# Attention stage written out tile by tile, routing in batches of eight tiles, mask and rotation in fewer instructions

### What is the reference?

```python
# B = 4 sequences of S = 2048 tokens, width 256, float32; token ids below 28
x = layernorm(concat(emb[ids], window3_mean(pca[ids]) @ proj_w + proj_b) @ fus_w + fus_b)
x = layernorm(x)
# linear attention, 16 heads of 16, state advanced in chunks of 64 tokens
h = rmsnorm(x) * s1
q, k = (elu(rope(heads(h @ W + b))) + 1 for W, b in ((Wq, bq), (Wk, bk)))
v, g = heads(h @ Wv + bv), sigmoid(heads(h @ Wg + bg))
for each chunk:                      # S, Z carried along a sequence
    S += k_c.T @ v_c;  Z += k_c.sum(0)
    out_c = g_c * (q_c @ S) / (q_c @ Z + 1e-6)
x1 = x + out @ Wo + bo
# 8 experts, top 2 of a softmax, capacity 1280 rows for each expert
probs = softmax(rmsnorm(x1) * s2 @ router_W + router_b)
top_p, top_i = top_k(probs, 2);  top_p /= top_p.sum(-1)
x2 = x1 + sum over chosen experts (while below capacity) of top_p * expert(rmsnorm(x1) * s2)
# then a soft mixture: 64 experts of 32 slots, dispatch and combine softmaxes over all tokens
```

### Which lines change?

All 80 steps of the attention stage are written out; the loops, and the semaphore increments that served as fences, go. Routing is done for eight tiles at once (the last two batches hold four), its parts spread over the steps 5 to 11 after the batch's last tile, with the scatters of a batch in the steps from 11 on; the ring of normed rows holds 16 tiles in place of 4. The logits are copied out of PSUM for each pair of tiles. The running ranks within a batch come from accumulated products on TensorE, one with the triangle and one with ones for each tile. The right side of the state product is 136 columns wide in place of 129, so that one instruction masks state and sums. The rotary table holds cosine, minus sine and sine; the rotation takes two products and one addition. Adding epsilon to the variances moves from VectorE to GpSimd, the division by D moves into the scale of ScalarE's squares, and the two products with the reciprocals become one. Small further edits take a semaphore of the combine stage out for a step counter and a fence out of the dispatch stage.

```diff
-K_DVE = 118
+ROUTE = 8
+ROUTED = [(8 * b, 8) for b in range(7)] + [(56, 4), (60, 4)]
...
-    return np.concatenate([np.cos(ang), np.sin(ang)], axis=1).astype(np.float32)
+    return np.concatenate([np.cos(ang), -np.sin(ang), np.sin(ang)], axis=1).astype(np.float32)
...
-        v1 = sb("v1", [P, 2, DH, P + 1])
+        v1 = sb("v1", [P, 2, DH, BDW])
...
-        xr = sb("xr", [P, 4, D])
+        xr = sb("xr", [P, XR, D])
...
-        def supersteps(eng, step, st=None, per_quad=0, before_batch=None):
...
-            def run(q, at, base):
-                if st is not None:
-                    st.base, st.n = base, 0
-                for u in range(4):
-                    step(at + u, (3 + u) % 4)
...
+        def supersteps(step, before_sequence=None):
+            for i in range(NT + XR):
+                if before_sequence is not None and i >= 3 and i - 3 in (TPB, 2 * TPB, 3 * TPB):
+                    before_sequence((i - 3) // TPB)
...
+        LOGITS, CHOICE, SECOND, PICKED, RANKED, PLACED, GATES, SCATTER = 5, 6, 7, 8, 9, 10, 11, 11
+        def batch_at(i, stage):
+            for b, (t, n) in enumerate(ROUTED):
+                if t + n + stage == i:
+                    return b
+            return None
...
                 for h in range(DH):
-                    mm = pe.matmul(p_kv[:, h * (P + 1):(h + 1) * (P + 1)],
+                    mm = pe.matmul(p_kv[:, h * BDW:(h + 1) * BDW],
...
+                if batch_at(i, PICKED) is not None:
+                    bt = batch_at(i, PICKED)
+                    n = ROUTED[bt][1]
+                    pe.wait_ge(S["picked"], bt + 1)
+                    wait(pe, S["norm1"], min(a + 1, NT))
+                    wait(pe, S["lcopy"], pairs_until(a))
+                    o, end = D + 2 * N_EXP, D + 2 * N_EXP + (n + 1) * N_EXP
+                    pe.matmul(p_tok[:, o:end], tri_b[:], picked[:, 0:n + 1, :].rearrange("p a b -> p (a b)"), start=True, stop=True, skip_group_check=True)
+                    for v in range(1, n + 1):
+                        mm = pe.matmul(p_tok[:, o + v * N_EXP:end], ones_b[:], picked[:, 0:n + 1 - v, :].rearrange("p a b -> p (a b)"),
+                                       start=False, stop=True, skip_group_check=True)
+                    mm.then_inc(S["rank_ps"], 1)
...
+                if batch_at(i, CHOICE) is not None:
+                    bt = batch_at(i, CHOICE)
+                    n = ROUTED[bt][1]
+                    act.wait_ge(S["lread"], bt + 1)
+                    act.activation(ex_r[:, 0:n], lg[:, 0:n], ACT.Exp).then_inc(S["ex_r"], 1)
...
-            def norm(rs, nb, mv, ve, pp, done):
+            def norm(rs, nb, mv, pp, done):
                 c = slice(pp, pp + 1)
-                pst.link(rsqrt(rs[:, c], ve[:, c]))
-                pst.link(pool.tensor_tensor(mr[:], mv[:, pp, 0:1], rs[:, c], ALU.mult))
-                pool.tensor_tensor(nb[:, c], mr[:], minus[:], ALU.mult).then_inc(S[done], 1)
+                pst.link(pool.tensor_scalar(ve[:], mv[:, pp, 1:2], EPS, None, ALU.add))
+                pst.link(rsqrt(rs[:, c], ve[:]))
+                pool.tensor_scalar(nb[:, c], mv[:, pp, 0:1], rs[:, c], -1.0, ALU.mult, ALU.mult).then_inc(S[done], 1)
...
+                for bt, (t0, n) in enumerate(ROUTED):
+                    v = i - (t0 + n + SCATTER)
+                    if not 0 <= v < n:
+                        continue
                     if v == 0:
-                        pool.wait_ge(S["rows"], pairs(e - 2))
-                        pst.fence()
-                    slot = (u - 8) % 4
+                        pool.wait_ge(S["rows"], bt + 1)
+                    t = t0 + v
                     for k in range(TOP):
-                        pool.indirect_dma_start(xd_dram, bass.IndirectOffsetOnAxis(ap=srow[:, slot // 2, k, v:v + 1], axis=0),
-                                                xr[:, slot, :], None, bounds_check=N_SLOT - 1,
-                                                oob_is_err=False).then_inc(scattered[slot], 16)
+                        pool.indirect_dma_start(xd_dram, bass.IndirectOffsetOnAxis(ap=srow[:, bt % 2, k, v:v + 1], axis=0),
+                                                xr[:, t % XR, :], None, bounds_check=N_SLOT - 1,
+                                                oob_is_err=False).then_inc(scattered[t % SC], 16)
...
-                    v = p_kv[:, 0:DH * (P + 1)].rearrange("p (h n) -> p h n", h=DH)
+                    v = p_kv[:, 0:DH * BDW].rearrange("p (h n) -> p h n", h=DH)
                     m = cst[:, C_BD:C_BD + BDW].rearrange("p (a n) -> p a n", a=1)
-                    dve.tensor_tensor(bd[:, ch, :, 0:P], v[:, :, 0:P], m[:, :, 0:P].broadcast_to([P, DH, P]), ALU.mult)
-                    dve.tensor_tensor(bd[:, ch, :, P:BDW], v[:, :, P:P + 1].broadcast_to([P, DH, HPH]),
-                                      m[:, :, P:BDW].broadcast_to([P, DH, HPH]), ALU.mult).then_inc(S["bd"], 1)
-                def statistics(src, stt, mv, ve, pp, done):
-                    st.fence()
+                    dve.tensor_tensor(bd[:, ch], v, m.broadcast_to([P, DH, BDW]), ALU.mult).then_inc(S["bd"], 1)
+                def statistics(src, stt, mv, pp, done):
                     st.link(dve.bn_stats(stt[:], src))
-                    st.fence()
-                    st.link(dve.bn_aggr(mv[:, pp, :], stt[:]))
-                    dve.tensor_scalar(ve[:, pp:pp + 1], mv[:, pp, 1:2], EPS, None, ALU.add).then_inc(S[done], 1)
+                    dve.bn_aggr(mv[:, pp, :], stt[:]).then_inc(S[done], 1)
...
+                if batch_at(i, GATES) is not None:
+                    route_gates(batch_at(i, GATES))
+                if batch_at(i, PLACED) is not None:
+                    route_rows(batch_at(i, PLACED))
+                if batch_at(i, RANKED) is not None:
+                    route_ranks(batch_at(i, RANKED))
+                if pair_at(i) is not None:
+                    route_logits(pair_at(i))
+                if batch_at(i, LOGITS) is not None:
+                    route_shift(batch_at(i, LOGITS))
+                if batch_at(i, CHOICE) is not None:
+                    route_first(batch_at(i, CHOICE))
+                if batch_at(i, SECOND) is not None:
+                    route_second(batch_at(i, SECOND))
+                if batch_at(i, PICKED) is not None:
+                    route_picked(batch_at(i, PICKED))
...
-                    cos, sin = tab[:, :, 0:HALF], tab[:, :, HALF:2 * HALF]
+                    G = 2 * HEADS
+                    cos = tab[:, :, 0:HALF].broadcast_to([P, 2 * G, HALF])
+                    sin = tab[:, :, HALF:3 * HALF].rearrange("p a (h i) -> p a h i", h=2).broadcast_to([P, G, 2, HALF])
                     src = p_qk[:].rearrange("p (g h i) -> p g h i", h=2, i=HALF)
-                    dst = rb_[:].rearrange("p (g h i) -> p g h i", h=2, i=HALF)
-                    G = 2 * HEADS
                     st.did(dve.tensor_tensor(ra[:].rearrange("p (g i) -> p g i", i=HALF), p_qk[:].rearrange("p (g i) -> p g i", i=HALF),
-                                             cos.broadcast_to([P, 2 * G, HALF]), ALU.mult))
-                    st.did(dve.tensor_tensor(dst[:, :, 0, :], src[:, :, 1, :], sin.broadcast_to([P, G, HALF]), ALU.mult))
-                    dve.tensor_tensor(dst[:, :, 1, :], src[:, :, 0, :], sin.broadcast_to([P, G, HALF]), ALU.mult).then_inc(S["rope_read"], 1)
+                                             cos, ALU.mult))
+                    dve.tensor_tensor(rb_[:].rearrange("p (g h i) -> p g h i", h=2, i=HALF), src[:, :, ::-1, :], sin, ALU.mult
+                                      ).then_inc(S["rope_read"], 1)
                     st.sync()
                     dve.wait_ge(S["rope_read"], b + 1)
-                    av = ra[:].rearrange("p (g h i) -> p g h i", h=2, i=HALF)
-                    ov = rp[:].rearrange("p (g h i) -> p g h i", h=2, i=HALF)
                     wait(dve, S["mn"], b)
                     wait(dve, S["ph"], b)
-                    dve.tensor_tensor(ov[:, :, 0, :], av[:, :, 0, :], dst[:, :, 0, :], ALU.subtract).then_inc(S["rp"], 1)
-                    dve.tensor_tensor(ov[:, :, 1, :], av[:, :, 1, :], dst[:, :, 1, :], ALU.add).then_inc(S["rp"], 1)
+                    dve.tensor_tensor(rp[:], ra[:], rb_[:], ALU.add).then_inc(S["rp"], 1)
...
-                    for h in range(DH):
-                        st.did(dve.tensor_tensor(avg[:, h * P:(h + 1) * P].rearrange("p (g i) -> p g i", i=DK),
-                                                 nv[:, h, 0:P].rearrange("p (g i) -> p g i", i=DK),
-                                                 rdn[:, h, :].rearrange("p (g a) -> p g a", a=1).broadcast_to([P, HPH, DK]), ALU.mult))
+                    st.link(dve.reciprocal(rdn[:], dn[:]))
+                    st.did(dve.tensor_tensor(avg[:].rearrange("p (h g i) -> p h g i", h=DH, i=DK),
+                                             nv[:, :, 0:P].rearrange("p h (g i) -> p h g i", i=DK),
```

(102 more changed lines are left out.)

213 lines of the change are left out of this document (62 added, 151 removed).

### What does the profiler show before the change?

The page is one execution under the profiler, slowest core; times in us unless marked ns, Lnnn a source line. Parts: engine busy times, 40 slices in busy tenths (PEclk is TensorE's granted clock), DMA queues, the critical chain, the costliest instruction groups (busy, mean ns, idle before and its releaser), DMA issues. The chain is left out here.

```text
span 3026.0 us, 47958 instructions
## 1 busy us (share of the span) xinstructions
PE 2626.6 (87%) x14830; PEld 2069.1 (68%) x14830; DVE 2241.0 (74%) x4853; ACT 1193.7 (39%) x2339; POOL 1526.8 (50%) x1757
## 2 busy tenths in 40 slices
PE   0788887888883999999289999999999579999999
PEld 0566665666663999999255555555556259999999
DVE  6677777777774665665289999999997467777775
ACT  0454444444542333333133333333333135555554
POOL 0465665555653222121256676667665125555556
PEclk9778778777776999999689999999999779999999
DMA  8000000000002223221222233233222663344341
GB/s 234 4 25 24 17 16 12 10 12 10 7 4 81 72 76 101 78 73 39 61 89 103 101 101 104 95 101 106 98 96 83 201 205 133 129 144 140 128 138 57
DMA packets 169014, 250.25 MB, mean 83 GB/s; under 512 B 33812, under 2 KB 83506, under 8 KB 168282
## 3 DMA queue, kind: packets, MB, share of 16 engines
q1 hardware_dynamic: 142904, 201.62, 20.2%
q0 software_dynamic: 15488, 35.49, 4.0%
q10 hardware_dynamic: 10402, 10.49, 1.0%
HBM read 140.77 MB, written 115.34 MB: 85 GB/s over the span
## 5 line engine op out<-in xcount | busy, mean ns | idle before, releaser
L1278 PE MATMUL disp_a<-disp_w,disp_xn 128*128 128x512 f32 x1024 | 461.6, 593 | 3.8 <-DVE slots_acc L1441 2.2
L1748 POOL TENSOR_TENSOR comb_c_lo<-comb_cc,comb_c_hi 128x512 fp32r<-128x512 f32 x256 | 330.4, 1294 | 250.8 <-ACT comb_c_hi L1725 238.7
L1315 ACT ACTIVATE disp_w<-disp_w 128x1024 f32<-128x1024 f32 x128 | 135.6, 1059 | 535.7 <-DVE disp_w L1418 535.7
L1278 PEld LDWEIGHTS disp_a<-disp_w,disp_xn 128*128 128x128 f32 x1024 | 193.3, 189 | 202.4 <-issue 181.7
L1701 PE MATMUL comb_y<-all_hi,comb_c_hi 128*128 128x256 f32 x1024 | 297.6, 291 | 3.9 <-POOL comb_c_lo L1748 3.9
L1701 PE MATMUL comb_y<-all_hi,comb_c_lo 128*128 128x256 f32 x1024 | 290.1, 283 | 0.0
L1701 PE MATMUL comb_y<-all_lo,comb_c_hi 128*128 128x256 f32 x1024 | 289.9, 283 | 0.0
L1346 POOL TENSOR_TENSOR disp_halves<-disp_w 128x512 f32<-128x512 f32 x128 | 165.5, 1293 | 195.7 <-ACT disp_w L1315 195.1
L1737 ACT ACTIVATE comb_e<-comb_l 128x512 f32<-128x512 f32 x256 | 153.0, 598 | 263.2 <-PE comb_l L1685 262.7
L130 PE MATMUL disp_l<-all_hi,disp_xT_hi 128*128 128x512 f32 x512 | 238.5, 466 | 16.0 <-ACT disp_lb L1317 15.9
L1351 POOL TENSOR_TENSOR disp_w<-disp_w,disp_ru 128x1024 f32<-128x1024 f32 x128 | 248.8, 1944 | 5.4 <-DVE disp_ru L1429 5.4
(11 more groups left out here) (270 smaller groups left out, 7708.5 us busy)
## 6 DMA issues: line engine op xcount, KB each, us to landing
scratch_logits<-disp_lb SPq DMA_DIRECT2D x128, 512.0 KB, 2.7
comb_lt<-scratch_logits SPq DMA_DIRECT2D x64, 1024.0 KB, 5.1
moe_raw<-L_attn_W SPq DMA_DIRECT2D x16, 1024.0 KB, 6.7
sexp_ew<-L_ffn_expert_w SPq DMA_DIRECT2D x64, 256.0 KB, 3.8
scratch_dispatched<-att_zero ACTq DMA_DIRECT2D x10, 1024.0 KB
moe_xrow<-scratch_dispatched SPq DMA_DIRECT2D x40, 256.0 KB, 4.2
scratch_expert_rows<-moe_y POOLq DMA_DIRECT2D x40, 256.0 KB, 3.1
out<-all_res SPq DMA_DIRECT2D x16, 512.0 KB, 6.8
```

The source lines that it names most:

```text
L1278: mm = pe.matmul(p_a[bank % 3][:], xn[:, g % 2, 2 * m + a, h * (P + 1):h * (P + 1) + P], w[:, k % RING, a * QS:(a + 1) * QS], start=m == 0 ...
L1315: act.activation(w[:, k % RING], w[:, k % RING], ACT.Exp).then_inc(S["e"], 1)
L1748: pool.tensor_tensor(c_lo[:, k % WEIGHTS, :], cc[:, k % WEIGHTS, :], c_hi[:, k % WEIGHTS, :].bitcast(F32), ALU.subtract).then_inc(S["clo"], 1)
```

### What were the times without the change?

| what | value |
|---|---|
| median of 3 runs | 3023.6 us |
| profiled execution, its own time | 3027.86 us |
| span of the trace | 3026.0 us |
| mean granted TensorE clock | 0.904 |
| busy in the span: TensorE, its weight loads | 2626.6 us, 2069.1 us |
| busy in the span: VectorE, ScalarE, GpSimd | 2241.0 us, 1193.7 us, 1526.8 us |
| instructions | 47958 |

### What happened to the run time?

Run time went down by 3.0%.

The changed kernel takes 2933.6 us (median of 4 runs, 2927.2 to 2935.9) beside 3025.2 us for the kernel before: a ratio of 0.9697, 95% interval 0.9682 to 0.9712, or 92 us less. The span of the profiled execution goes from 3026.0 to 2930.6 us. All of it lies in the attention stage. The first expert product starts at 971.0 us before and at 875.1 us after, 95.9 us earlier, and from there to the end it is 2055.0 and 2055.5 us.

What follows compares the result with a forecast made beforehand. The attention tile, a ring between VectorE and TensorE, was expected to fall from 12.9 to 10.8 us, held by TensorE and GpSimd's chain with ScalarE: 3024 - 134 + 8 = 2898 us; predicted 2897 us, range 2825 to 2950.

Steps and rivals of the forecast that it cites:

- the tiles: Attention stage: each of 64 tiles falls from 12.9 to 10.8 us, 2.1 x 64 = 134 us saved.
- the end: End of the attention stage: the last batch's routing and scatters come after the last tile, adding about 8 us.
- VectorE's work taken from the tile one for one: Attention tile: 4.2 us of VectorE's time removed, all on the ring, alone leaving 8.7 us; not all of it expected.
- a ring through VectorE: Attention tile: VectorE's features release TensorE's state product, which releases the mask; no engine is full.
- The stop: Attention tile: 10.8 us expected, as TensorE keeps its 10.6 us and GpSimd's chain with ScalarE 10 to 10.5.
- gaps and turns: VectorE in the attention tile: estimated savings of 0.5 us for link gaps and router waits, 0.5 for the loop's turns.
- The loop's turns: Attention stage loop: VectorE's issue time at the turns, estimated at 0.5 us a tile saved.
- Batching: VectorE's routing in the attention stage: 3.2 us a tile becomes 1.0 in batches of eight, 2.2 us less.
- GpSimd's chain with ScalarE: Attention tile: two scatters, four powers and the waits between stay on GpSimd; chain estimated at 10 to 10.5 us.
- TensorE's clock as the way to the slower side: Attention stage: newly spread waits keep TensorE at 1.2 GHz, tile about 14 us, kernel near 3095 us; slower 0.04.
- TensorE's own busy time: Attention tile: TensorE keeps its 10.6 us, less only what a higher clock returns.

### Why was the prediction right, and which of its steps missed?

The change made the kernel faster by 92 us (2933.6 beside 3025.2 us), where 127 us to 2897 us had been forecast, with a range up to 2950. The direction and the stage were right, the likeliest time 37 us too low. By the traces 30 of these lie in two terms: the tiles gave 115 us where 134 had been forecast, and the end cost 18.5 us in place of 8.

**The main cause.** The gain comes from shorter tiles in the attention stage, 11.1 in place of 12.9 us (115 us), less 18.5 us between the last tile and the last scatter. With them TensorE waits less: before the state products it stands idle 0.8 us a tile in place of 2.0, and its mean clock in tiles 16 to 55 is 0.85 in place of 0.78. The gain has no single source: the written-out steps, the batches and the small norm edits bring 25 to 35 us each. In steps, each measured by a kernel of its own as a share of the kernel before, with 1% about 30 us:

| kernel | ratio | step | tile in the trace, us |
|---|---|---|---|
| before | 1 | | 12.94 |
| steps written out | 0.9884 | 35 us | 12.20 |
| and routing in batches | 0.9801 | 25 us | 11.59 |
| and the small norm edits (additions of epsilon to GpSimd, no products with 1/D, no fences) | 0.9714 | 26 us | 11.15 |
| and mask, rotation, normalisation in fewer instructions (the change) | 0.9697 | 5 us, not told from 0 | 11.12 |

The steps go by the medians and ratios of all runs. A tile is that of one profiled execution; with the steps written out that took 2980.4 us beside a median of 2988.0, so its 12.20 is on the low side. Another order of the steps could share the gain out differently.

**VectorE's work taken from the tile one for one: wrong.** The prediction took the tile for a ring through VectorE, counted 4.2 us of VectorE's time a tile as saved, which would leave 8.7 us, and then stopped at 10.8 us for the other engines. The stop was close, the picture behind it was not. VectorE's busy time fell by 2.5 us a tile, from 10.1 to 7.6 (3.2 of the 4.2 were instructions, the rest gaps and turns), and the same tiles got 1.9 us shorter. Near the end point VectorE's work is no longer worth its time: with mask, rotation and normalisation in their old instructions, 0.28 us a tile of VectorE's busy time, the kernel took 2938.1 in place of 2933.6 us, where one for one would have been 18 us. These instructions had been counted at 0.7 us, by their durations; in the trace they overlap their neighbours. The changed kernel's VectorE waits 33.1 us for the query and key projection in 35 tiles, so it has time to spare there. The heading of the change names batches, mask and rotation; two of these three brought next to nothing.

**The loop's turns, sized at 0.5 us a tile: about right, if anything too small.** Writing out the steps alone gave 35 us by the ratio, 0.56 us a tile, and 0.74 us (12.94 to 12.20) by the two traces, of which the later is of an execution 8 us below its median. In the trace of before most turns show an idle time of 2.1 to 2.9 us on VectorE labelled issue, once in four tiles, which is 0.6.

**Batching, 2.2 us of VectorE's work a tile: sized well, worth less.** VectorE's busy time over tiles 16 to 55 went from 400.0 us with the steps written out to 324.2 us with batches, 1.9 us a tile. These tiles got 0.36 us shorter each, the mean of all 0.6; the difference lies mostly in tiles 5 to 15, whose scatters had moved to later tiles (that these are the reason was not tried apart). Batching has two prices. One is the end: the last ranks and scatters come after the last tile, forecast at 8 us and measured at 18.5. The other is a wait that the prediction did not see, though it stood in the diff: the rank products had moved behind the embedding product, which shares their bank, and so behind this tile's norm. TensorE idles 3.1 to 3.4 us before four of the nine groups, the next projections come at 1.2 GHz (every 0.43 us in place of 0.23), and the tile takes 15.1 to 16.5 us, where most others take 9.3 to 12. With the rank products moved ahead the kernel took 2914.8 us, and its mean tile is 10.8 us, the forecast's value; with the ranks also read a step later, 2905.3 us. So the two edits together are worth about 28 us. The first took a wait away and brought a shorter one for the same bank, 2.5 us before the router's logits. That the second acts through the tiles is not shown: its trace has a tile of 10.8 us as well. The Trainium skill, "PSUM — Partial Sum Buffer", section "PSUM bank collisions raise a hardware error", asks for semaphores by bank and partition quadrant, or simply by bank, and not by address. The waits in this trace follow that rule: norm, logits and ranks lie in columns of the bank that do not overlap, and TensorE still waits.

**GpSimd's chain with ScalarE, estimated at 10 to 10.5 us a tile: right for most tiles at the full clock.** The first sixteen tiles have no scatters yet, and most of them take 9.0 to 10.0 us; later ones at a clock of 1.00 have a median of 10.4. With one scatter a tile in place of two (the second row of each token left out) that median falls to 9.4 us, and the kernel to 2890.6 us; by its trace 31 us lie in the tiles and 18.5 us in the scatters after the last one. But many tiles run below the full clock, and the mean fell by 0.5 us and not by 1.

**TensorE's clock as the way to the slower side: it did not come.** The prediction feared waits that keep TensorE at 1.2 GHz throughout, and a tile of 14 us. The granted clock over tiles 16 to 55 rose from 0.78 to 0.85, while TensorE waits less. Long tiles still go with a low clock: 9.5 to 10.4 us at 1.00, 12.0 at 0.72, 13.8 at 0.54 in one batch. TensorE's own busy time, put at 10.6 us less what the clock returns, fell from 11.2 to 10.1 us.

What stays open: which of the small norm edits brought their 26 us (GpSimd's two products less, VectorE's two additions or the fences). They were not tried apart. Nor is it shown why some tiles still drop to about 0.6 of the clock when the bank's waits are gone; one of them follows a wait of 1.9 us for the feature map, as it does in the changed kernel.

### What carries over to other kernels?

Where several engines pass a tile round, busy time taken from one of them pays only until the next one's wait ends last: look, in the trace of the shortened kernel, at who waits before the step that was shortened. When work is batched or moved, go through every buffer and bank that it shares with the steady work: a wait on this tile's result in place of the last one's cost here its own length of about 3 us, with a stretch at half clock behind it. Count what a deeper pipeline leaves behind the last tile, by its stages and not by its work. Where durations are added up to size an edit, check in a trace whether neighbouring instructions overlap: here 0.7 us of added durations were 0.28 us of busy time.

### What did the hardware show that was not expected?

- A wait of 2.5 us of TensorE (for the logits) and one of 3.1 us (for the rank products) went with 6.8 and 13.7 us at 1.2 GHz, and the tiles, about 10 us long otherwise, took 14.2 and 16.2 us.
- The loop cost 35 us in 52 steps with a body of four tiles. VectorE alone stood still for 2.1 to 2.9 us at most of its turns.
- Two scatters of about 1.0 us each on GpSimd, which is busy 7.4 us in a tile of 10.4, still set the pace of most tiles at the full clock: with one left out the median of these tiles fell by 1.0 us.
- Neighbouring instructions of VectorE overlap in the trace: the product with the sine starts 0.61 us after the one with the cosine, which lasts 0.69 us.
